# Latent keys and first-branch values: rounded and remainder parts stacked on 96 contraction rows

## What was changed

Each sequence's 32 latent channels are also loaded three times, one under the other, into a tile `lat` of 96 rows: rounded, remainder, rounded. Two weight tiles are filled once at the start of the second part, with the rows rounded, rounded, remainder. The contraction over 96 rows is then the sum of the three products. `k_nope` takes one product in place of three; in `q_project` the three products shrink from 384 to 256 columns, and one product of 128 columns is added for the values. The first use of `nk` moves from `k_nope` to `q_transposes`, and its wait with it.

```diff
+        lat = sb("a_lat", [3 * KL, T], F32R)
+        wlk = sb("a_wlk", [3 * KL, H * NOPE], F32R)
+        wlv = sb("a_wlv", [3 * KL, G, HG * VH], F32R)
...
+                def load_stacked_latents(b):
+                    for n, hl in enumerate((0, 1, 0)):
+                        sp.dma_start(lat[n * KL:(n + 1) * KL, :].bitcast(F32), nt_d[b][QL:P, hl, :]).then_inc(s["lat_in"], 16)
...
                             load_sel(*nxt(b, g, 2))
+                        if g == 1 and not last:
+                            sp.wait_ge(s["kn_ps"], step(b, G - 1) + 1)
+                            load_stacked_latents(b + 1)
...
                 load_latents(0)
+                for n, hl in enumerate((0, 0, 1)):
+                    rows = slice(n * KL, (n + 1) * KL)
+                    sp.dma_start(wlk[rows, :].bitcast(F32), wn[QL:P, hl, 1, :].bitcast(F32)).then_inc(s["wl_in"], 16)
+                    sp.dma_start(wlv[rows, :, :].bitcast(F32), wq[QL:P, hl, :, QR:RC].bitcast(F32)).then_inc(s["wl_in"], 16)
+                load_stacked_latents(0)
                 load_plain_latents(0)
                 load_seq(0)
...
-                def project(w, x, g, t):
+                def project(w, x, g, t, width):
                     for n, (i, j) in enumerate([(0, 0), (1, 0), (0, 1)]):
-                        last = nc.tensor.matmul(pj[:, t, 0:RC], x[:, j, t * P:(t + 1) * P], w[:, i, g, :], start=(n == 0), stop=(n == 2))
+                        last = nc.tensor.matmul(pj[:, t, 0:width], x[:, j, t * P:(t + 1) * P], w[:, i, g, 0:width], start=(n == 0), stop=(n == 2))
...
-                    project(wq, nt, g, t).then_inc(s["pq"], 1)
+                    if g == 0 and t == 0:
+                        pe.wait_ge(s["lat_in"], 48 * (b + 1))
+                    project(wq, nt, g, t, QR)
+                    nc.tensor.matmul(pj[:, t, QR:RC], lat[:, t * P:(t + 1) * P], wlv[:, g, :], start=True, stop=True).then_inc(s["pq"], 1)
...
                 def k_nope(b, g):
-                    if g == 0:
-                        pe.wait_ge(s["nk_in"], 16 * (b + 1))
-                    plain(sc[:, 1, 0:T], 1, nk, g).then_inc(s["kn_ps"], 1)
+                    nc.tensor.matmul(sc[:, 1, 0:T], wlk[:, g * P:(g + 1) * P], lat[:, :], start=True, stop=True).then_inc(s["kn_ps"], 1)
...
-                        project(wk, xt, g, t).then_inc(s["pkw"], 1)
+                        project(wk, xt, g, t, RC).then_inc(s["pkw"], 1)
...
+                    if g == 0:
+                        pe.wait_ge(s["nk_in"], 16 * (b + 1))
                     plain(pj[:, 1, 0:T], 0, nk, g).then_inc(s["qn_ps"], 1)
...
                 selected("start")
+                pe.wait_ge(s["wl_in"], 96)
                 for t in range(NT):
                     q_project(0, 0, t)
```

More of the change, by code:

```diff
@@ L868, in attend @@
         sel_bank = [x[:, :, :].rearrange("p a c -> p (a c)") for x in (av, dn)]
-        names = ("sk_ps sk_used sk_nope sv_done sk_tok skT_ps skt_done mtok_zero rows_set xt_in nt_in nk_in kr_in res_in out_done "
+        names = ("sk_ps sk_used sk_nope sv_done sk_tok skT_ps skt_done mtok_zero rows_set xt_in nt_in nk_in lat_in wl_in kr_in res_in out_done "
                  "pq pkw kn_ps trq_ps trk_ps qn_ps kwn_ps mx_ps mT_ps sc_ps s2_ps av_ps av2_ps op_ps "
```

## The program it belongs to

```python
nq  = _rms(x @ w_cq, g_qnorm)                       # 96 channels
q   = concat([nq @ w_dq_nope, rope(nq @ w_dq_rope)])
ckv = _rms(x @ w_ckv, g_kvnorm)                     # 32 channels
k_nope = (ckv @ w_dk_nope)                          # 16 heads x 32
v1     = (ckv @ w_dv)                               # 16 heads x 32
k1 = concat([k_nope, rope(x @ w_krope)])
a1 = _attn(q, k1, v1, causal=True)                  # first branch
# a2: 32 selected tokens, a3: full-width keys and values; out = gated sum @ w_proj
```

## Where the time went without the edit

| what | value |
|---|---|
| median of three runs | 1584.72 us |
| span of the profiled execution | 1579.6 us |
| TensorE (PE) busy | 1499.8 us, 95% |
| VectorE (DVE) busy | 1259.8 us, 80% |
| ScalarE (ACT) busy | 921.5 us, 58% |
| GpSimd (POOL) busy | 603.1 us, 38% |
| chain that ended last | PE 42%, DVE 16%, ACT 11% |
| one step, 901.03 to 918.48 us: PE, DVE, ACT, POOL busy | 16.93, 14.70, 11.56, 8.82 us |

### Its profile

One profiled execution on the slowest core, in us unless ns is written; L12 is line 12 of the kernel. 1 busy time (PEld: TensorE's weight loads), 2 busy tenths in 40 slices (PEclk: granted clock), 3 DMA queues, 4 the chain that ended last, 5 costly groups with the idle time before them and its releaser, 6 DMA issues.

```text
span 1579.6 us, 42212 instructions
## 1 busy us (share of the span) xinstructions
PE 1499.8 (95%) x13034; PEld 1190.4 (75%) x13034; DVE 1259.8 (80%) x4401; ACT 921.5 (58%) x2313; POOL 603.1 (38%) x1000
## 2 busy tenths in 40 slices
PE   4999999999789999999999999999999999999997
PEld 3888888888467777777777777777777777777775
DVE  5675657666778898888888898888888898888883
ACT  4444434443556666666656666666656666666664
POOL 4100000002444455444545454444544454444543
PEclk8999999999999999999999999999999999999999
DMA  5401111010310101010100101010000101010000
GB/s 172 97 25 44 43 44 40 28 38 7 106 41 20 26 12 33 3 32 6 30 17 18 29 6 33 3 32 8 28 17 18 32 5 32 3 32 10 27 11 5
DMA packets 78637, 47.92 MB, mean 30 GB/s; under 512 B 26096, under 2 KB 71664, under 8 KB 78576
## 3 DMA queue, kind: packets, MB, share of 16 engines
q1 hardware_dynamic: 78576, 47.20, 10.8%
HBM read 29.34 MB, written 17.83 MB: 30 GB/s over the span
## 4 chain that ended last, share of the span: by engine, by line
PE 42%; DVE 16%; ACT 11%; issue 5%; POOL 0%; DMA 0%; ACTq 0%; DVEq 0%; POOLq 0%
PE pj L984 7%; PE dn L1134 6%; PE av L1134 6%; ACT qt L1306 5%; DVE qt L1426 5%; DVE kw L1431 5%; PE sc L1107 5%; PE mx L1057 3%; DVE kwb L1421 3%; PE sc L1115 2%; PE sc L1108 2%; PE mx L1150 2%; PE mx L1062 2%; DVE qb L1421 2%; PE mx L1058 2%
## 5 line engine op out<-in xcount | busy, mean ns | idle before, releaser
L1626 POOL TENSOR_SCALAR_AFFINE_SELECT prob<-prob 128x256 f32<-128x256 f32 x512 | 229.6, 472 | 436.2 <-ACT prob L1311 436.2
L1464 DVE CUSTOM_DVE_ANT_0 junk<-mx,const 128x128 bf16<-128x128 f32 (+1 forms) x1024 | 303.4, 353 | 28.6 <-PE mx L1058 27.8
L1311 ACT ACTIVATE prob<-sc 128x384 f32<-128x384 f32 x512 | 235.3, 485 | 106.0 <-PE sc L1108 102.6
L715 PE MATMUL ph<-xhl,w 128*128 128x512 f32 x864 | 225.3, 410 | 8.9 <-DVE hid L545 8.6
L1306 ACT COPY qt<-mx 32x256 f32<-32x256 f32 x256 | 92.8, 363 | 196.7 <-PE mx L1093 191.9
L400 ACT ACTIVATE silu<-ph 128x512 f32<-128x512 f32 x144 | 85.2, 597 | 199.5 <-PE ph L715 199.4
L715 PEld LDWEIGHTS ph<-xhl,w 128*128 128x128 f32 x864 | 161.1, 193 | 47.0 <-DVE hid L545 11.8
L1107 PE MATMUL sc<-qt,k 128*128 128x256 f32 x512 | 164.6, 403 | 16.1 <-ACT prob L1311 14.5
L545 DVE TENSOR_TENSOR hid<-ph,silu 128x512 f32<-128x512 f32 x144 | 97.0, 689 | 85.6 <-ACT silu L400 84.3
L1618 POOL TENSOR_TENSOR tok_k<-rcos_k,rsin_k 128x256 f32<-128x256 f32 x128 | 118.3, 945 | 115.2 <-DVE rsin_k L1407 115.2
L1107 PE MATMUL sc<-qt,kw 128*128 128x256 f32 x512 | 156.7, 388 | 0.0
(11 more groups left out here) (189 smaller groups left out, 3407.1 us busy)
## 6 DMA issues: line engine op xcount, KB each, us to landing
xt_d<-xhl SPq DMA_DIRECT2D x16, 256.0 KB, 2.5
nt_d<-nhl SPq DMA_DIRECT2D x16, 256.0 KB, 2.5
a_nt<-nt_d SPq DMA_DIRECT2D x16, 256.0 KB, 2.7
a_nk<-nt_d SPq DMA_DIRECT2D x16, 256.0 KB, 2.6
a_xt<-xt_d SPq DMA_DIRECT2D x16, 256.0 KB, 2.7
vc<-vs_d SPq DMA_DIRECT2D x256, 4.0 KB, 1.5
ks_d<-s_kt SPq DMA_DIRECT2D x16, 192.0 KB, 2.4
ks<-ks_d SPq DMA_DIRECT2D x64, 48.0 KB, 1.8
```

The source lines that it names most:

```text
L715: last = nc.tensor.matmul(ph[:, 2 * c + j, :], w[wi], x[xi], start=(n == 0), stop=(n == 2))
L1311: nc.scalar.activation(prob[g % 2][:, i, j, :], sc[:, j, 0:TQ], ACT.Exp, scale=SCALE).then_inc(s["exp_done"], 1)
L1464: nc.vector.tensor_tensor_reduce(out=junk[:, n, 0:width], in0=bank[:, at:at + width], in1=cst("mask")[:, T - width:T], scale=1.0, scalar=- ...
L1626: ins = nc.gpsimd.affine_select(out=at[j], in_=at[j], compare_op=ALU.is_ge, fill=0.0, base=0, pattern=[[0, 2], [1, P]], channel_multiplier=-1)
```

## A guess before measuring

TensorE was taken as busy nearly throughout, with VectorE's cast and row maximum limiting 22 us of saved work to about 12 us; 1584.7 - 12 + 3 for the start gave about 1575 us, range 1562 to 1584.

## On the chip

Change in run time: -0.64%.

The changed kernel took 1573.29 us (median of four, 1572.74 to 1574.02) against 1584.72 us (median of four, 1580.77 to 1585.4): a ratio of 0.9936, 95% interval 0.9924 to 0.9948, or 10.1 us less (8.2 to 12.0) on 1584.72; the medians alone are 11.4 us apart. The experiments further down stand against twenty later runs of the kernel before, with a median of 1582.06 us, of which one, at 2886.09 us, was in a slow state and is left out of the comparisons. The profiled execution took 1574.02 us, with a span of 1572.3 us.

A forecast was written before the change was run, and what follows sets the result against it.

The forecast's parts named there:

- TensorE waits for a cast of VectorE in the middle of a step: Attention step: TensorE already waits 0.31 us for VectorE's cast before 909.19, so nothing saved ahead of that counts.
- VectorE's row maximum cuts the rest to about 0.2 us a step: Rough product at 913.39 needs VectorE's row maximum, ending near 913.2; the keys' 0.35 us shrink to about 0.2, about 12 us.
- The keys save 0.35 us and the query projection comes out even: Latent keys: two fewer products at 0.18 us save 0.35 us a step; query projection saves 0.12 us a tile, pays 0.13.
- The start costs 3 us: Start of second part: nine more transfers at about 0.4 us each delay TensorE's first projection up to 4 us, partly hidden.
- The way to no gain, a 128-column product at a quarter of the column rate: Two such products cost 0.3 us a step, time near 1586 us; within 0.3% given 0.25, slower 0.07.

## Afterwards

### Why the prediction was right, point by point

The forecast was 1575 us and the measured time is 1573.29 us. **The main cause: one product in place of three for the keys, and narrower query projections, free TensorE of 0.46 us in each step of the attention (some 17.4 us before), but in 46 ordinary steps only 0.17 us of it is kept, since the rough score products of TensorE then wait for a row maximum of VectorE; the 15 steps with the output projection keep 0.42 us. Together that is 14.0 us of the loop, and the added transfers at the start of the second part take some 4.4 us back, which leaves 9.6 us; 10.1 us (8.2 to 12.0) were measured.** The forecast was 12 us less for the loop and 3 more for the start. The limits were named rightly; that the sum comes so close is in part luck, since the loop gave more and the start took more than forecast.

- *TensorE waits for a cast of VectorE in the middle of a step, and what is saved ahead of it doesn't count.* Right. The first tile of the query projection takes 0.50 us where it took 0.61, and the wait for the cast grew from 0.31 to 0.41 us; with the projection put back as it was, the waits for the cast add up to 14.5 us, against 19.5 us with the whole change. It holds for ordinary steps: in the 15 steps with the output projection, where TensorE doesn't wait for the cast, both tiles count, 18.43 to 18.23 us.
- *VectorE's row maximum cuts the rest to about 0.2 us a step, 12 us in all.* Right in kind, and shown: with the rough products that need the maximum moved behind the next weighted values, the ordinary step of the changed kernel falls from 17.27 to 17.10 us and the time to 1565.37 us, while the same move does nothing in the kernel before (ratio 1.0008, 0.9997 to 1.0019). The size was off in two ways that in part cancel: 0.17 us in ordinary steps, and 0.42 us where the output projection falls, which the forecast didn't tell apart; together 14.0 us.
- *The keys save 0.35 us and the query projection comes out even.* This is the step that was mis-sized. The keys save 0.24 us: three products took 0.53 us from start to start of the next work, but one takes 0.29, not a third. So each of the two that went was worth 0.12 us, as much as a 256-column rough product in the same step (911.03 to 911.15), and the other 0.17 us of the stretch stayed. The query projection saves 0.11 us a tile: the narrower products take 0.44 us instead of 0.61, 0.17 less and not 0.12, and the added product of 128 columns takes 0.06 us (912.11 to 912.17), not 0.13. In all these places 128 columns more or fewer are worth about 0.06 us. Behind the cast, keys and one tile are 0.35 us again, by luck, so that the error did not show in the sum.
- *The start costs 3 us.* Rather too little, though just inside what was measured: with the transfers alone the kernel before becomes 4.4 us slower (2.8 to 6.0), and its steps don't change. Each of the nine issues takes 0.5 to 0.7 us, not 0.4, and TensorE's first projection starts 4.9 us later. TensorE's granted clock is at its lower level around it (0.50 from 396 to 408 us in the profile after), but a like stretch stands elsewhere in the profile before (0.84 and 0.73 from 436 to 444 us), and what it adds was not tested.
- *The way to no gain, a 128-column product at a quarter of the column rate.* It did not come: the product takes 0.06 us, and the three products of 256 columns just ahead of it 0.44 us (911.67 to 912.11), 0.07 us per 128 columns. Its price was also summed wrongly: 0.3 us lost of 0.35 leaves 0.05 us a step, some 3 us less, and with 3 us for the start that is near 1584.6 us, not 1586; and one of the two products lies ahead of VectorE's cast, where by the forecast's own reading it would have cost next to nothing, which leaves 0.2 us a step.

That stacking three parts on 96 contraction rows costs nothing extra on TensorE fits the Trainium skill, "TensorE: Matmul & The Clock Gate", Part 2, Step-by-step, which puts a product's streaming time at its number of columns and says that the number of rows doesn't matter to the weight load; this case's trace agrees, with 0.06 us for the 128-column product over 96 rows, and weight loads of 190 ns both over 96 rows and over 128.

### What to carry to other kernels

A product saved on the busiest engine is worth its time only up to the next wait behind it: lay the timelines of the two engines side by side and measure the slack at each place where the busy engine needs the other, for here 0.2 us of slack decided over 0.35 us of saving. Where such a limit shows, see whether independent work can go ahead of the wait; here moving one group of four small products gave 8 us on top, without any work saved. Price a product that goes by the distance between two like products, not by a share of the stretch it stands in: a third of 0.53 us was 0.18, and the products were worth 0.12. And price the one-time loads that a change needs: nine small transfers ahead of the first product cost almost a third of what the loop gained.

### What the runs showed that was not expected

The added transfers, though small, are slower to issue than the large one ahead of them: 0.60 to 0.68 us for each 64 KB weight fill and 0.5 us for each 32 KB piece of the latents, against 0.36 us for a 256 KB load. Size alone doesn't say it, since a 48 KB load of the same kernel (412.74 us) is issued in 0.34 us; what does was not tested. The Trainium skill, "DMA: Bandwidth & Descriptors", Rules for kernel authors, advises to join small transfers, as under 64 KB one pays mostly overhead; the trace agrees in that the 256 KB load landed in 2.7 us and a 32 KB piece still took 1.7 us.

The granted clock falls to its lower level at least once around the start of the second part in every profile, but not at the same place: before, at 436 to 444 us (0.84 and 0.73); after, at 396 to 408 us (0.50) and again at 444 to 448 us (0.77); in the kernel before with one group of products moved, at 396 to 400 us (0.50) and twice more up to 448 us (0.70 and 0.67 at the lowest). The kernel before ran from 1579.1 to 1585.5 us in its later runs. Whether this stretch makes that spread was not tested.
